# Layer 1's gate pass: VectorE makes the low parts instead of GpSimd

### What is the reference?

```python
h = silu(einsum('bsh,hi->bsi', x, w_gate)) * einsum('bsh,hi->bsi', x, w_up)
g = h.reshape(B, S, I // 4, 4)
_, idx = top_k(abs(g), 2)                 # the two largest of each four are kept
h_sparse = (g * mask_of(idx)).reshape(B, S, I)
ffn = einsum('bsi,ih->bsh', h_sparse, w_down)
...
x = x + attention(layernorm(x)) * silu(ffn)
```

### What does the change do?

In layer 1 the subtractions of `low_part` and `low_qk` leave GpSimd's instruction stream and are issued by VectorE. `low_part` of chunk 0 of the half a block back comes ahead of `hidden` of chunk 0, that of chunk 1 ahead of chunk 1, and those of chunks 2 and 3 ahead of chunk 2. `low_qk` follows `hidden` of chunk 2. Behind the last block they stand between and behind the sections of the selection. GpSimd keeps only the power for the inverse deviation. Layer 0 stays as it was.

```diff
+    def low_part(ops, engine, k, half, m):
+        w = MEMB[half * NCH + m]
+        engine.wait_ge(high_done, hidden_no(k, half, m) + 1)
+        ops.tensor_tensor(hT[1][0:w, half, m], hid[0:w, half, m], hT[0][0:w, half, m].bitcast(F32),
+                          ALU.subtract).then_inc(low_done, 1)
+
+    def low_qk(ops, engine, k, c):
+        for w in range(2):
+            engine.wait_ge(mid_done, qk_no(k, c, w) + 1)
+            ops.tensor_tensor(parts[:, c, w, 2], rest[:, w], parts[:, c, w, 1], ALU.subtract).then_inc(qk_low, 1)
...
         for k in range(BLOCKS):
             for half in range(2):
                 split = first_half_ahead(k, half)
-                if sparse:
-                    if half == 0 and k < BLOCKS - 1:
+                for m in range(NCH):
+                    if half == 0 and m == (0 if sparse else 1) and k < BLOCKS - 1:
                         inverse_deviation(k + 1)
-                    low_qk(k, half)
-                for m in range(NCH):
-                    if not sparse and half == 0 and m == 1 and k < BLOCKS - 1:
-                        inverse_deviation(k + 1)
-                    if split:
-                        low_part(*split, m)
+                    if split and not sparse:
+                        low_part(nc.gpsimd, pool, *split, m)
                     if not sparse and m == 1:
-                        low_qk(k, half)
-        for m in range(NCH):
-            low_part(BLOCKS - 1, 1, m)
+                        low_qk(nc.gpsimd, pool, k, half)
+        if not sparse:
+            for m in range(NCH):
+                low_part(nc.gpsimd, pool, BLOCKS - 1, 1, m)
...
                     if half and m == NCH - 1 and k < BLOCKS - 1:
                         low_xT(k + 1)
+                    if sparse and k:
+                        for earlier in ((0,), (1,), (2, 3), ())[m]:
+                            low_part(nc.vector, dve, k - 1, half, earlier)
                     hidden(k, half, m)
+                    if sparse and m == 2:
+                        low_qk(nc.vector, dve, k, half)
...
             for section in range(4):
                 two_of_four(BLOCKS - 1, 1, section)
+                low_part(nc.vector, dve, BLOCKS - 1, 0, section)
+            for m in range(NCH):
+                low_part(nc.vector, dve, BLOCKS - 1, 1, m)
```

More of the change, by code:

```diff
@@ L417, in inverse_deviation @@
             nc.gpsimd.tensor_tensor(rstd[:], var_eps[:], minus_half[:], ALU.pow).then_inc(rstd_done, 1)
[L419 to L428, removed]
         inverse_deviation(0)
```

### Where does the old version spend its time?

One profiled execution on the slowest core, in us unless ns is written; L12 is line 12 of the kernel. 1 busy time (PEld: TensorE's weight loads), 2 busy tenths in 40 slices (PEclk: granted clock), 3 DMA queues, 4 the chain that ended last, 5 costly groups with the idle time before them and its releaser, 6 DMA issues. The chain is left out here.

```text
span 1828.7 us, 28220 instructions
## 1 busy us (share of the span) xinstructions
PE 1613.8 (88%) x10822; PEld 888.9 (49%) x10822; DVE 1314.2 (72%) x1832; ACT 948.5 (52%) x1354; POOL 618.1 (34%) x744
## 2 busy tenths in 40 slices
PE   4999948999999999975999999974899999999996
PEld 3888723334334333324788888861333433333332
DVE  6656467787777777715988888767777777777761
ACT  3555503666666666663444444420566566566564
POOL 1555501224224224241333333330132423423324
PEclk9999957999999999986999999986999999999998
DMA  3343285344534524013222221119442542533401
GB/s 107 128 140 117 99 154 74 84 59 88 102 46 94 106 37 105 2 42 122 86 70 70 70 68 61 59 41 139 87 69 36 127 73 42 134 61 53 89 2 47
DMA packets 118791, 145.89 MB, mean 80 GB/s; under 512 B 9728, under 2 KB 91776, under 8 KB 118400
## 3 DMA queue, kind: packets, MB, share of 16 engines
q1 hardware_dynamic: 118656, 144.09, 35.5%
HBM read 92.41 MB, written 50.86 MB: 78 GB/s over the span
## 5 line engine op out<-in xcount | busy, mean ns | idle before, releaser
L1117 DVE TENSOR_REDUCE a_max_in<-a_ps_ring 128x2 f32<-128x1024 f32 (+3 forms) x768 | 719.7, 951 | 222.5 <-PE a_ps_ring L1249 180.6
L1085 ACT ACTIVATE a_probs<-a_ps_ring 128x1024 f32<-128x1024 f32 (+3 forms) x768 | 609.1, 809 | 395.0 <-PE a_ps_ring L1227 393.1
L1227 PE MATMUL a_ps_ring<-a_q_stack,a_k_stack 99*128 99x512 bf16 (+3 forms) x1536 | 377.7, 329 | 40.3 <-DVE a_max_in L1117 29.2
L1245 PE MATMUL a_ps_ring<-a_k_stack,a_q_stack 96*128 96x512 bf16 (+3 forms) x1536 | 396.8, 343 | 5.0 <-DVE a_max_in L1117 3.9
L1004 POOL TENSOR_SCALAR_AFFINE_SELECT a_probs<-a_probs 128x512 f32<-128x512 f32 x256 | 162.6, 635 | 548.0 <-ACT a_probs L1085 547.9
L1266 PE MATMUL a_ps_pv<-a_probs,a_v 128*17 128x512 f32 (+3 forms) x3072 | 323.3, 492 | 12.6 <-POOL a_probs L1004 7.6
L697 PE MATMUL f_ps_up<-f_xT,f_up 128*128 128x512 f32 (+1 forms) x1152 | 290.1, 403 | 30.4 <-DVE f_hid L568 19.0
L1245 PEld LDWEIGHTS a_ps_ring<-a_k_stack,a_q_stack 96*128 96x128 bf16 x1536 | 116.5, 100 | 305.1 <-ACT a_probs L1085 144.8
L697 PEld LDWEIGHTS f_ps_up<-f_xT,f_up 128*128 128x128 f32 (+1 forms) x1152 | 213.5, 189 | 89.3 <-DVE f_hid L568 25.4
L422 POOL TENSOR_TENSOR f_hT<-f_hid,f_hT 128x512 fp32r<-128x512 f32 x112 | 163.8, 1480 | 220.8 <-ACT f_hT L478 220.8
L1227 PEld LDWEIGHTS a_ps_ring<-a_q_stack,a_k_stack 99*128 99x128 bf16 x1536 | 103.6, 97 | 173.5 <-DVE a_max_in L1117 126.0
(11 more groups left out here) (98 smaller groups left out, 1246.4 us busy)
## 6 DMA issues: line engine op xcount, KB each, us to landing
qk_parts<-f_parts SPq DMA_DIRECT2D x32, 768.0 KB, 5.9
a_q_stack<-qk_parts SPq DMA_DIRECT2D x192, 128.0 KB, 6.6
a_k_stack<-qk_parts SPq DMA_DIRECT2D x192, 128.0 KB, 7.1
values<-f_v_out SPq DMA_DIRECT2D x16, 544.0 KB, 4.3
a_v<-values SPq DMA_DIRECT2D x8, 1088.0 KB, 11.3
gate<-f_g_out SPq DMA_DIRECT2D x16, 512.0 KB, 3.0
a_g_in<-gate SPq DMA_DIRECT2D x32, 256.0 KB, 3.2
f_x_in<-in_x SPq DMA_DIRECT2D x8, 512.0 KB, 4.5
```

Of the source, the lines that this page charges most:

```text
L1085: nc.scalar.activation(probs[:, at:at + 2, 0:w], ps_ring[:, scores_ring(no), :, 0:w], ACT.Exp).then_inc(exp_done, 1)
L1117: nc.vector.tensor_reduce(max_in[:, gn % 2, piece, 2 * p:2 * p + 2, i], ps_ring[:, max_ring(no), :, 0:w], AX.X, ALU.max).then_inc(max_take ...
L1227: ins = nc.tensor.matmul(ps_ring[:, scores_ring(no), e, 0:w], k_stack[0:PRODUCTS + MAXROWS, head, j * P:(j + 1) * P], q_stack[0:PRODUCTS + ...
L1245: ins = nc.tensor.matmul(out[:, e, 0:w], q_stack[0:PRODUCTS, head, i * P:(i + 1) * P], k_stack[0:PRODUCTS, head, piece * BANK:piece * BANK ...
```

### How fast was the old version?

| what | value |
|---|---|
| time, median of 3 | 1826.95 us (1824.95 to 1829.57) |
| the profiled execution | 1830.38 us, its span 1828.7 us |
| busy over the span | TensorE 88%, VectorE 72%, ScalarE 52%, GpSimd 34% |
| gate pass 1 (about 865 to 1237 us), 980 to 1020 | TensorE 37.07 us, VectorE 37.64, ScalarE 16.69, GpSimd 17.76; granted clock 1.00 |
| period of a steady block in it | 46.3 us (`hid` of chunk 0 at 984.99 and 1031.32) |
| TensorE's waits for GpSimd behind the last block | 8.37 and 3.83 us |

### What was expected?

In layer 1's gate pass TensorE and VectorE are both nearly full, so which waits in a block decides; 1827 + 19 (six blocks) - 1.5 (last half block) gave about 1844 us, range 1832 to 1855.

### Did it help?

Change in run time: +2.0%.

| what | before | changed |
|---|---|---|
| time, median | 1825.2 us (1824.04 to 1829.57, 6 runs) | 1862.62 us (1860.24 to 1863.81, 6 runs) |
| ratio | 1 | 1.0199, 95% interval 1.0186 to 1.0212 |
| span of the profiled execution | 1828.7 us | 1859.3 us |
| gate pass 1, from the load of x (826.43; 820.73) to the end of the last silu (1236.17; 1263.56) | 409.7 us | 442.8 us |
| attention 1, from its first operation to the end | 589.1 us | 592.3 us |

The kernel became 37.4 us slower. In the profiled executions the pass that was changed is 33.1 us longer, and the pass behind it 3.2 us, in its first 70 us. Gate pass 1 also began 5.7 us earlier than in the execution of before, in passes that the change does not touch; that is why the two spans stand only 30.6 us apart. Over the six kernels of this document it began between 820.73 and 826.75 us, behind code that is the same in all of them.

What follows compares the result with a forecast made beforehand.

Steps and rivals of the forecast that it cites:

- VectorE's total hardly changes: Steady block of layer 1's gate pass: VectorE gets back 8.4 us, takes on twelve subtractions, 7.7 us.
- The later start of down: First half of a block: down starts 3.0 us later, awaiting low parts 2 and 3; the earlier 1.6 us wait goes.
- The cost in the six blocks: Six blocks with both old low parts and a normalization: 3.1 us more each, 19 us together.
- Block 7 "about nothing": Block 7 of layer 1's gate pass: the change costs about nothing there.
- Behind the last block 1.5 us given back: Last half block, where TensorE waited 8.4 and 3.8 us: about 1.5 us given back.
- The strongest way to the other side: Down bound elsewhere, only shorter first comparisons count: eight blocks lose 1.6 and 1.3 us waits, 20 us; 1808 us; faster 0.06.
- The load rival: In the experiments: VectorE's added subtractions cost time wherever they stand; queries and keys alone 1847 us, kept products alone 1840.

### Why the kernel became slower, and where the prediction missed

**The main cause.** TensorE waits for low parts that VectorE makes too late in its order. In the first half of a block the low parts 2 and 3 stand behind chunk 1, the votes and two normalizations. TensorE reaches the down matmuls and waits 4.78 us for them; before, it waited 1.6 us earlier in the half and then found down's operands ready. During the long wait the granted clock falls, and down takes 8.4 us instead of 5.77. With nothing changed but the place of the low parts, all four ahead of chunk 0's product, the kernel took 1811.82 us: 50.8 us less than the changed kernel (1862.62 us), and faster than the kernel before (1825.4 us). Gate pass 1 alone took 393.0 us in that order, 442.8 in the changed kernel and 409.7 before.

**VectorE's total hardly changes: right.** The prediction set 8.4 us given back a block against 7.7 us added. VectorE was busy 38.81 us in a steady block, 39.75 us before. The price taken from a comparison, 0.64 us a subtraction, was 0.62 to 0.69 us in the traces. What is given back is the slowing beside GpSimd: four comparisons took 5.82 us beside GpSimd's subtractions and take 2.50 us alone. The Trainium skill, "SBUF — State Buffer", section "SBUF: two separate sides", says that an operation of VectorE with two inputs in SBUF and an operation of GpSimd that reads SBUF exclude each other for a whole instruction; the trace agrees, since the operation with one input in PSUM (`hid`, 0.67 to 0.69 us) was never slow, also where it ran beside a subtraction of GpSimd, and GpSimd was slowed as well: four subtractions took 6.38 us beside the comparisons, and two alone, behind the last block, 2.48 us.

**The later start of down: right.** Forecast was 3.0 us later in the first half with the 1.6 us wait gone, a new wait of about 4.6 us. Measured were 3.1 us and 4.78 us. In the second half a new wait of about 1.5 us was to replace one of 1.3; it was 0.59 us, and the half became 0.36 us shorter.

**The cost in the six blocks: mis-sized, and this is the step that failed.** The sum had 3.1 us a block, 19 us. Measured were 4.95 us in a steady block and 30.2 us in the six (the first of them cost half a microsecond more). The missing term is the clock: the prediction kept a lower clock only for the upper end of its range and left it out of the sum. Down's 2.6 us more, six times, are 15.8 us. With the wait filled by matmuls that nothing reads, down took 5.87 us and the kernel 1847.78 us, 14.8 us less (gate pass 1 16.8 us less, 15.1 of it in the six downs). That this comes near the 1844 of the forecast, which had no clock term, is in part luck: the sum had too much for the six blocks and left out the terms named below. Without that term the six blocks would have cost about 14.4 us, less than the 19 of the sum, because chunk 3's product no longer queues on VectorE (0.4 us) and the second half gained 0.36 us. The Trainium skill, "TensorE: Matmul & The Clock Gate", section "HAM oscillation — how this bites in real kernels", describes a kernel in which a wait ahead of every tile lets the clock fall and every tile starts slowly; the granted clock of 0.50 through the first 4.7 us of down is that picture.

**Block 7 "about nothing": wrong.** It cost 3.4 us: a wait of 2.60 us ahead of down, and 7.42 us for down.

**Behind the last block 1.5 us given back: right in size, by luck.** It was 1.6 us. The forecast took it from TensorE's two waits there, 8.37 and 3.83 us, but waiting did not shrink: it became a single wait of 12.86 us. What shrank are the two downs, 13.74 us together instead of 7.45 and 8.52. Before, each of the two began at a low granted clock behind its own wait (0.53 and 0.50 in their first 3.8 and 3.5 us); now the first alone does (0.50), and the clock stands at 1.00 when the second ends.

**Not in the sum at all:** 1.1 us in block 0, and 3.2 us in the attention pass behind. In block 0 the stretch up to the first comparisons was 0.7 us shorter. The second half took 19.3 us instead of 17.5 in every kernel in which VectorE makes the low parts of queries and keys, and 17.5 us where GpSimd kept them; they stand ahead of the next block's transposed input, for which TensorE waited 2.9 us instead of 1.7; that this is the whole of it was not tested. Whether the 3.2 us of the attention pass belong to the change at all is not shown; the last section tells of it.

**The strongest way to the other side, 1808 us if only the shorter comparisons counted:** its condition did not hold in the changed kernel, but it is near what the other order reached (1811.82 us), since there down is no longer late, the wait for `hid` in the first half shrinks from 1.60 to 0.70 us, and the one of 1.32 us in the second half goes.

**The load rival.** More subtractions on VectorE were never the trouble. Those of queries and keys alone left the time at 1826.06 us; those of the kept products alone, with less on VectorE than in the change, gave 1880.69 us and a gate pass 1 of 457.1 us, 14.2 longer than in the change, since GpSimd's remaining subtractions ran beside the votes ahead of the late low parts and stretched TensorE's wait to 6.70 us.

### What carries over to other kernels?

When work moves to an engine that has room for it, look first for the instruction that the critical engine will wait for, and count what stands ahead of it in the new order; the same instructions in the same number were 50.8 us apart by their order alone. And before explaining a few us between two kernels, see whether they lie in the part that was changed: here the unchanged passes ahead of it differed by up to 6 us. When the count leaves TensorE idle for several microseconds that it did not idle before, price the matmuls behind the wait at the lower clock too: here that term (2.6 us a block) was nearly as large as the delay that caused it (3.1 us). VectorE ran its two-input operations faster once GpSimd was silent beside it (2.50 us for four comparisons instead of 5.82), but two subtractions left on GpSimd beside the votes on the critical path made the kernel slower than moving all of them.

### What did the runs show of the hardware that was not expected?

The same wait did not always lower the clock. Ahead of block 7's down TensorE waited 2.60 us in two kernels. In the changed kernel that down took 7.42 us (granted clock 0.67 in its first 2.2 us, then 0.51 for 2 us), and in the kernel with the filled waits 5.87 us at 1.00. The waits of 4.6 to 4.8 us, six of them, were followed by a slow down each time (8.31 to 8.58 us), and the waits of 6.5 to 6.7 us by downs of 7.20 to 8.57 us, so here a longer wait did not cost more clock.

The pass behind the change is 3.2 us longer, and the difference arises between 46 and 66 us after its first operation: VectorE's 33rd operation begins 45.8 or 45.9 us after the first in both kernels, its 49th 62.9 us after it before and 66.4 us in the changed kernel. The window row of the changed kernel, 50 to 60 us after the first operation:

```profile
1317.00:1327.00 10.00, 8.24 (x39) 3.23 (x37) 6.59 (x7) 3.62 (x5) 1.28 (x2) 0.58 1.08 137
```

and of the kernel before:

```profile
1289.60:1299.60 10.00, 8.00 (x61) 3.31 (x58) 8.41 (x9) 4.92 (x7) 1.92 (x3) 1.00 1.08 132
```

The granted clock was 0.58 in one and 1.00 in the other. With all low parts first it was 1.00, and the pass took 587.6 us; with only queries and keys moved it was 0.68, and the pass took 590.2 us; with the filled waits and with only the kept products moved it was 0.58 and 0.57, and the pass took 592.3 and 592.2 us. Attention pass 0, which no edit touches, shows the same: one stretch between the same two operations of VectorE took 51.14 us in the kernel before (266.15 to 317.29) and 47.82 in the changed one (263.64 to 311.46), 3.3 us less. From 290 to 300 us the granted clock was 0.67 before and 1.00 in the changed kernel. So it is not shown that the 3.2 us belong to the change; what decides when the clock rises there stays open.
